# A gelu left in PSUM, and elu plus one as one maximum, in a fused audio-tower kernel

**Profile.** The page is one execution under the profiler, slowest core; times in us unless marked ns, Lnnn a source line. Parts: engine busy times, 40 slices in busy tenths (PEclk is TensorE's granted clock), DMA queues, the critical chain, the costliest instruction groups (busy, mean ns, idle before and its releaser), DMA issues.

```text
span 9623.4 us, 144101 instructions
## 1 busy us (share of the span) xinstructions
PE 7877.8 (82%) x31102; PEld 5648.4 (59%) x31102; DVE 7246.3 (75%) x38149; ACT 5584.5 (58%) x10056; POOL 7146.5 (74%) x7318
## 2 busy tenths in 40 slices
PE   8788787888878788887888878888887888778752
PEld 6556565666656566565666656566565666456530
DVE  3677877778787777888778787777877778777664
ACT  3555565666656566565666656566565666556542
POOL 0777777777777777777777777777777777777777
PEclk8889898899988899898899988899898999789875
DMA  0334445445554545555455555545555455454443
GB/s 29 106 106 131 131 138 149 148 142 151 148 148 149 142 147 150 148 152 149 147 148 147 150 148 148 151 142 149 147 147 153 147 144 149 143 144 134 138 129 101
DMA packets 983195, 1339.45 MB, mean 139 GB/s; under 512 B 599121, under 2 KB 730578, under 8 KB 967570
## 3 DMA queue, kind: packets, MB, share of 16 engines
q0 software_dynamic: 350208, 956.77, 34.4%
q1 hardware_dynamic: 632082, 373.03, 13.6%
HBM read 1203.41 MB, written 126.62 MB: 138 GB/s over the span
## 4 chain that ended last, share of the span: by engine, by line
PE 32%; POOL 30%; DVE 17%; issue 14%; ACT 5%; DMA 1%; DVEq 0%; POOLq 0%; SPq 0%; ACTq 0%
POOL ring L486 30%; PE bank_a L558 5%; PE bank_c L558 4%; DVE ring L1378 3%; PE bank_u L679 3%; PE bank_d L700 3%; PE bank_s L645 2%; PE bank_c L590 2%; PE bank_d L718 2%; PE bank_b L570 2%; PE bank_a L599 2%; DVE half_u L1215 2%; PE bank_b L599 1%; DVE half L1210 1%; PE bank_d L708 1%
## 5 line engine op out<-in xcount | busy, mean ns | idle before, releaser
L486 POOL DMA_INDIRECT ring<-in_experts,expert x7296 | 7144.0, 979 | 2462.9 <-issue 2389.8
L1378 DVE CUSTOM_DVE_ANT_0 ring<-ring,tok 128x128 f32<-128x128 f32 x7296 | 1614.0, 285 | 470.5 <-DMA ring<-in_experts,expert 452.6
L679 PE MATMUL bank_u<-ring,ident 128*128 128x512 f32 x1824 | 1086.0, 685 | 188.5 <-ACT ring L947 137.3
L947 ACT ACTIVATE ring<-ring,val 128x128 f32<-128x128 f32 x3648 | 1147.5, 390 | 57.8 <-DVE val L1392 51.4
L1401 DVE SCALAR_TENSOR_TENSOR acc<-ring,val,acc 128x128 f32<-128x128 f32 x3192 | 901.7, 343 | 12.6 <-DVE val L1392 0.4
L700 PE MATMUL bank_d<-dense_q,down 128*128 128x256 f32 x1792 | 607.2, 470 | 356.1 <-DVE dense_acc L1335 271.8
L938 ACT ACTIVATE gelu<-dot 128x16 f32<-128x16 f32 x456 | 98.3, 216 | 1373.7 <-DVE dot L1378 1372.7
L558 PE MATMUL bank_a<-h,dw 128*128 128x256 f32 x3584 | 858.0, 391 | 5.2 <-issue 5.2
L558 PE MATMUL bank_c<-h,dw 128*128 128x256 f32 x3584 | 815.9, 378 | 0.0
L708 PE MATMUL bank_d<-gate,up 128*128 128x256 f32 x1792 | 559.3, 441 | 299.8 <-DVE gate L1325 299.5
L558 PEld LDWEIGHTS bank_a<-h,dw 128*128 128x128 f32 x3584 | 668.9, 192 | 154.3 <-issue 66.5
(11 more groups left out here) (200 smaller groups left out, 15366.2 us busy)
## 6 DMA issues: line engine op xcount, KB each, us to landing
ring<-in_experts,expert POOLq DMA_INDIRECT x7296
masks_d<-staged SPq DMA_DIRECT2D x112, 1024.0 KB
mask<-masks_d SPq DMA_DIRECT2D x224, 512.0 KB
down<-in_down_t SPq DMA_DIRECT2D x448, 128.0 KB
up<-in_up_b SPq DMA_DIRECT2D x448, 128.0 KB
out<-outt SPq DMA_DIRECT2D x114, 64.0 KB
xin<-in_x SPq DMA_DIRECT2D x32, 200.0 KB
w<-in_w SPq DMA_DIRECT2D x2, 1536.0 KB
```

The source lines that it names most:

```text
L486: pool.indirect_dma_start(ring[:, slot % RING, k, :], None, t["experts"], bass.IndirectOffsetOnAxis(ap=expert[:, g % 2, col:col + 1], axis=0),
L679: mm(bank_u[:, :].rearrange("p (k d) -> p k d", d=DIM), ident[:, :], ring[:, slot % RING, ON_DVE:TOPK, DIM:2 * DIM], start=(head == 0), st ...
L947: last = activate(up_row, up_row, ACT.Copy, scale=val[:, pair % 2, col:col + 1])
L1378: last = v.tensor_tensor_reduce(ring[:, r, k, 0:DIM], ring[:, r, k, 0:DIM], tok[:, g % 2, 0:DIM], 1.0, 0.0, ALU.mult, ALU.add, d[:, col:co ...
```

**Starting point.**

| | before |
|---|---|
| median of the runs | 9628.91 us |
| profiled execution, its own time | 9625.17 us |
| span of the profile | 9623.4 us |
| PE busy | 7877.8 us (82%) |
| VectorE (DVE) busy | 7246.3 us (75%) |
| GpSimd (POOL) busy | 7146.5 us (74%), 7318 instructions |
| ScalarE (ACT) busy | 5584.5 us (58%) |
| chain that ended last | PE 32%, POOL 30%, DVE 17%, issue 14%, ACT 5% |
| gathers (line 486) | first starts at 223.9 us, last at 9609.4 us |
| gate multiply (line 1325), 448 times | 689 ns each |
| additions of elu (lines 1168, 1169), 32 times each | 681 and 679 ns |
| a 128 x 512 scalar operation from PSUM (line 1153) | 751 ns |
| burst's gelu (line 962), PSUM to SBUF, 448 times | 597 ns each |

**Task.**

```python
# token mixer: embedding conv, 8 x (depthwise conv, layer norm, w1, gelu, w2, residual), layer norm
h = tok(x)                                          # (32, 512, 128)
# attention on _layernorm(h), 8 heads of 16
Q = jax.nn.elu(Q) + 1.0
K = jax.nn.elu(K) + 1.0
KV = jnp.einsum('bhnd,bhne->bhde', K, V)
Q_KV = jnp.einsum('bhnd,bhde->bhne', Q, KV)
normalizer = jnp.einsum('bhnd,bhd->bhn', Q, K.sum(axis=2))
h = h + (Q_KV / (normalizer[..., None] + 1e-06)) @ Wo.T + bo
# experts on _layernorm(h): 8 heads, each its top 8 of 128 x 128 experts
sub_scores = jnp.einsum('nhcf,hcef->nhce', qh, keys)
# ... two top-8 lists, their 64 sums, top 8 of those -> indices, best_s
x = jnp.einsum('nd,nhkd->nhk', q_tok, w_down_embed[indices])
vals = jax.nn.gelu(x) * jax.nn.softmax(best_s, axis=-1)
h = h + jnp.einsum('nhk,nhkd->nd', vals, w_up_embed[indices])
```

**Patch.** The burst's gelu writes its result back to bank_d; VectorE reads it there, multiplies by the mask and writes gate in SBUF. For elu(x) + 1, which is exp(min(x, 0)) + max(x, 0) before, the two maxima (q_pos, k_pos) are no longer computed; after the exponential one instruction each computes max(x + 1, exp(min(x, 0))). For Q it reads x from the bank bank_c0 and adds a vector bq_one = bq + 1, made once at the start.

```diff
-        q_exp, q_pos, q_elu = hb, xhat, hin
+        q_exp, q_num, q_elu = hb, xhat, hin
...
-                activate(gate[:, :, :].rearrange("p a t -> p (a t)"), bank_d[:, :], ACT.Gelu_apprx_tanh)\
-                    .then_inc(gelu_done, 1)
+                activate(bank_d[:, :], bank_d[:, :], ACT.Gelu_apprx_tanh).then_inc(gelu_done, 1)
...
                 v.tensor_scalar(k_exp[:, :, :], kvt[:, :, 0:DIM], 0.0, None, ALU.min).then_inc(clamped, 1)
-                step(v.tensor_scalar(q_pos[:, :], q_in, vecs[:, 4:5], 0.0, ALU.add, ALU.max))
-                step(v.tensor_scalar(k_pos[:, :, :], kvt[:, :, 0:DIM], 0.0, None, ALU.max))
...
-                v.tensor_tensor(q_elu[:, :], q_exp[:, :], q_pos[:, :], ALU.add)
-                v.tensor_tensor(k_elu[:, :, :], k_exp[:, :, :], k_pos[:, :, :], ALU.add).then_inc(elued, 1)
+                v.scalar_tensor_tensor(out=q_elu[:, :], in0=bank_c[0][:, :], scalar=bq_one[:, :], in1=q_exp[:, :],
+                                       op0=ALU.add, op1=ALU.max)
+                v.scalar_tensor_tensor(out=k_elu[:, :, :], in0=kvt[:, :, 0:DIM], scalar=1.0, in1=k_exp[:, :, :],
+                                       op0=ALU.add, op1=ALU.max).then_inc(elued, 1)
...
-                g = gate[:, :, :].rearrange("p a (u t) -> p a u t", t=STAGED)
-                v.tensor_tensor(g, g, mask[:, i // 2 % 2, :, a:a + 2, :].rearrange("p u a t -> p a u t"), ALU.mult)\
+                v.tensor_tensor(gate[:, :, :].rearrange("p a (u t) -> p a u t", t=STAGED),
+                                bank_d[:, :].rearrange("p (a u t) -> p a u t", a=2, t=STAGED),
+                                mask[:, i // 2 % 2, :, a:a + 2, :].rearrange("p u a t -> p a u t"), ALU.mult)\
                     .then_inc(gated_d, 1)
...
+            after(step(v.tensor_scalar(bq_one[:, :], vecs[:, 4:5], 1.0, None, ALU.add)))
```

More of the change, by code:

```diff
@@ L198, in build @@
         gamma = sb("gamma", [P, LAYERS])
+        bq_one = sb("bq_one", [P, 1])
         xin = sb("xin", [CIN, SEQ + 2 * PAD])
@@ L213, in build @@
         qc = sb("qc", [P, SEQ])
-        q_exp, q_pos, q_elu = hb, xhat, hin
+        q_exp, q_num, q_elu = hb, xhat, hin
         kvt = sb("kvt", [P, TILES, 2 * DIM + 1])
-        k_exp, k_pos, k_elu = (act[:, j, :].rearrange("p (i d) -> p i d", i=TILES) for j in range(FBLK))
+        k_exp, k_elu = (act[:, j, :].rearrange("p (i d) -> p i d", i=TILES) for j in range(2))
         kv_sum = sb("kv_sum", [P, 1])
@@ L932, in copy_num @@
                 act_e.wait_ge(mix_made, at(38, m * 2 + 2))
-                activate(q_pos[:, :], bank_c[1][:, :], ACT.Copy).then_inc(num_copied, 1)
+                activate(q_num[:, :], bank_c[1][:, :], ACT.Copy).then_inc(num_copied, 1)
             def gelu_pair(q, pair):
@@ L1193, in divide @@
                 dve.wait_ge(den_spread, at(56, m + 1))
-                v.tensor_tensor(mixed[:, :], q_pos[:, :], bank_a[:, :], ALU.mult).then_inc(mix_done, 1)
+                v.tensor_tensor(mixed[:, :], q_num[:, :], bank_a[:, :], ALU.mult).then_inc(mix_done, 1)
             def add_attn(m):
```

**Outcome.** The kernel now needs 0.61% less time.

The changed kernel takes 9565.04 us (median of four runs, 9558.9 to 9569.38) against 9629.68 us (9626.67 to 9633.53) for the kernel before on the same chip: ratio 0.9939, 95% interval 0.9924 to 0.9953. It is faster by 64.6 us.

What follows compares the result with a forecast made beforehand. GpSimd's gathers were taken to set the end. About 50 us from gathers no longer delayed by the gate multiply, plus perhaps 10 us of row-sum waits, gave 60 us less: 9570 us, range 9530 to 9628.

Steps and rivals of the forecast that it cites:

- GpSimd's gathers set the end: Whole kernel: 7296 gathers of 979 ns, 7140.1 us, plus 2241.4 us idle and the start at 223.9 us give 9605 us.
- The gate multiply from PSUM no longer delays gathers: Bursts: with one multiply operand moved to PSUM, most of the gathers' delay, about 50 us, was expected to go.
- The example given for it: Gather overlapping a two-SBUF gate multiply (at 4082.78) took 1.16 us; one overlapping a PSUM-reading multiply (at 4092.48) took 0.96.
- Its size: Tail bursts: 14 ns on 12 gathers, 0.17 us a burst, up to 76 us over 448 bursts; about 50 us expected.
- Ten microseconds back from the waits for the row sums: Gather stretch: of 34 us VectorE saving, mostly hidden, perhaps 10 us of the 51.8 us row-sum wait comes back.
- The elu instructions: Each of 32 batches: two maxima dropped, two additions become combined instructions of about 750 ns; 1.06 us a batch, 34 us.
- The gate multiply at 666 ns: Burst's gate multiply on VectorE: reading PSUM it takes 666 rather than 689 ns, the rate of the division.
- the gelu stay at 597 ns: Burst's gelu on ScalarE: assumed to take the same 597 ns writing PSUM instead of SBUF.
- The way to the other side: Bursts: remaining SBUF operand and result delay gathers as much, PSUM write lengthens gelu; ends at 9640 us; slower given 0.05.

**Why the prediction was right, and which sizes were off.**

The prediction was 9570 us, 60 us less than before; measured were 9565.0 us, 64.6 less. The main cause of the saving: a gather that started while VectorE multiplied the gelu by the mask from two SBUF inputs was held up, 1158 ns on average, and with the gelu read from PSUM it is not, 946 ns. One comparison that the prediction leaned on was misread, and several sizes were off.

- **GpSimd's gathers set the end.** Right. Their busy time fell by 77.9 us and their idle time rose by 14.3 us, and the difference, 63.6 us, is nearly the fall of the span, 64.1 us. What shows it is a pair of runs: with the burst part alone (gelu and gate multiply), VectorE's busy time fell from 7246.3 to 7215.7 us, the gathers' by 76.6 us and the time by 53.7 us; with the elu part alone VectorE's fell as much, to 7215.0 us, the gathers' not at all, and the time by only 8.4 us. VectorE's busy time is not the measure; what it does to the gathers is.
- **The gate multiply from PSUM no longer delays gathers.** Right, and shown by swapping the input alone. With the multiply reading two SBUF inputs of the same size, and all else as changed, the kernel took 9614.4 us and a gather 979 ns; with it reading PSUM, and ScalarE back to writing SBUF, 9559.5 us and 968 ns. Of 295 gathers that began inside such a multiply before, the mean was 1158 ns; of 277 after, 946 ns. The Trainium skill, in "SBUF — State Buffer", section "Who interferes with whom", says that a VectorE instruction with two SBUF inputs contends with a GpSimd instruction that reads SBUF, and one with at most one such input, outside the two-port modes, does not. The traces agree, if a gather counts as an instruction that reads SBUF: 1158 to 1169 ns in the three kernels that multiply from two SBUF inputs, 946 to 947 ns in the three that multiply from PSUM and SBUF. A gather's indices lie in SBUF (the tile expert), and reading them may be where the two meet; no run tried that by itself.
- **The example given for it.** Misread, though the conclusion was right. The prediction set a gather of 1.16 us beside a multiply of two SBUF operands against one of 0.96 us beside a multiply reading PSUM. The lines below show that the first began 0.35 us after its multiply, and the second 0.35 us before its own. A gather already running when a multiply begins is hardly longer with two SBUF inputs either (345 of them before, median 950 ns), so this pair could not tell the two kinds of input apart.
- **Its size.** It was put at up to 76 us from the tail, where gathers took 14 ns more than in the head, with 12 gathers a burst, and then at "most of this", 50 us. The gathers' time fell by 77.9 us, but the gathers that began inside a gate multiply account for 62.4 us of it, 0.14 us a burst and not 0.17; that the bound of 76 us came so near 77.9 is in part luck. The other 15.5 us are spread over gathers that did not start inside a gate multiply, and their cause was not settled. The median gather went from 949 to 946 ns between these two traces, but it was 946 ns also with the elu part alone, where the gathers' sum stayed at 7144.8 us (7144.0 before), so these 3 ns are no part of the effect.
- **Ten microseconds back from the waits for the row sums.** Near for the elu part, wrong for the change as a whole. The elu part alone cut these waits from 51.8 to 33.6 us and the time by 8.4 us, with an interval that reaches to no change. The burst part alone raised them to 80.2 us, presumably since faster gathers run sooner into ring slots that are not free; with both they are 60.3 us. The prediction had no term for that rise. The gathers' busy time fell 28 us more than forecast and their idle time rose 14.3 us instead of falling by 10; the two errors offset each other, which is why the total came within 5 us.
- **The elu instructions.** Forecast at about 750 ns each; the one that reads PSUM took 745 ns, the one from SBUF 679 ns, no more than the addition that it replaced. The saving was 743 + 456 + 681 + 679 - 745 - 679 = 1135 ns a batch, 36 us of VectorE, of which 8.4 us reached the time.
- **The gate multiply at 666 ns.** Wrong, it stayed at 687 ns (689 before), and nothing depended on it. Nor did the gelu stay at 597 ns; written to PSUM it took 582 ns. The Trainium skill, in "ScalarE: Activation LUTs", section "Step-by-step: what each stage is for", calls PSUM the lower-latency destination for ScalarE. The trace agrees, by 15 ns, but with that instruction put back to SBUF the kernel took 9559.5 us, no more than the changed one.
- **The way to the other side**, one SBUF input delaying the gathers as much as two, did not occur: the excess of such gathers was 0.3 us in all.

The two gathers of the example and the multiplies beside them, from the kernel before:

```profile
4083.13 1.16 POOL L486 DMA_INDIRECT ring<-in_experts,expert  x1 [0.30 <-issue]
...
4082.78 0.69 DVE L1325 TENSOR_TENSOR gate<-gate,mask 128x512 f32<-128x512 f32 x1
...
4092.13 0.96 POOL L486 DMA_INDIRECT ring<-in_experts,expert  x1 [0.30 <-issue]
...
4092.48 0.42 DVE L1137 TENSOR_TENSOR xhat<-shift,bank_b 128x256 f32<-128x256 f32 x1 [0.21 <-DVE acc L1401]
```

**What to carry to other kernels.**

Where GpSimd issues indirect DMAs back to back and sets the pace, look at which VectorE instructions run when one of them starts. Here a multiply of 689 ns with two SBUF inputs cost the gathers 0.14 us each time on average, and moving one input to PSUM removed that without making the multiply any faster. A saving on VectorE's own time is worth only what it takes off GpSimd's waits, here 8.4 of 36 us. When the pacing engine gets faster, count on the waits behind it to grow: 28 of 77 us in the run with the burst part alone.

The changed kernel still has such instructions. The largest are the comparisons that build the one-hot rows (hot_a, from key_iota and col_a, both in SBUF); 261 gathers start inside one of them, with a mean of 1163 ns, 56.9 us above 945 ns each. That moving one of their inputs would give this back was not tried.

```profile
L1307 DVE TENSOR_TENSOR hot_a<-key_iota,col_a 128x512 f32<-128x512 f32 x448 | 308.8, 689 | 11.1 <-DVE summed_d L1409 3.5 <-DVE outt L1425 2.6
```

**What the runs showed of the hardware that was not expected.**

- With one input in PSUM nothing of the delay is left in these runs: though the other input and the result are in SBUF, gathers started inside a gate multiply took 946 ns, as any undelayed one. A cost from the remaining SBUF accesses had been thought possible.
- A gather that starts within a multiply of two SBUF inputs is held longer the more of the multiply is left. In the kernel before, those with 500 to 600 ns left took 1369 ns on average (54 gathers), with 300 to 400 ns left 1157 ns (130), with less than 200 ns left 958 ns (51). Gathers that were already running when a multiply began took 982 ns (345, median 950).
- At nearly the same start it is the multiply that gives way. In 18 cases in the kernel before, the gather started at most 44 ns after the multiply; there the gather took 945 to 950 ns and the multiply 722 to 766 ns, its other lengths staying below 710 ns. With the input in PSUM no multiply took over 693 ns. The rows give the shortest, median and longest multiply in ns, before and after:

```profile
L1325 DVE TENSOR_TENSOR gate<-gate,mask x448: 671/686/766, 1399.2 to 9303.4; 128x512 f32<-128x512 f32 x150
...
L1324 DVE TENSOR_TENSOR gate<-bank_d,mask x448: 671/687/693, 1399.2 to 9242.0; 128x512 f32<-128x512 f32 x150
```

- A combined instruction from two SBUF inputs took 679 ns for 128 x 512, as much as a plain addition (679 ns), and the gate multiply 687 ns from PSUM with the interleaved mask, against 668 ns for the plain multiply of the attention from PSUM.
